# DLRM tower on one core: dense loads, direct pairs of tile 0 and bank copies of the last tile moved

### Which function is being tuned?

```python
e = jnp.stack([tbl_0[ids[:, 0]], ..., tbl_25[ids[:, 25]]], axis=1)     # 512 x 26 x 128
combined = jnp.concatenate([dense[:, None, :], e], axis=1)              # 512 x 27 x 128
inter = jnp.einsum('bnd,bmd->bnm', combined, combined)[:, triu_i, triu_j]   # 351 pairs
z = jnp.concatenate([dense, inter], axis=1)
h = jnp.concatenate([z, dense], axis=1)
h = jnp.maximum(h @ W_top1 + b_top1, 0.0)      # 607 -> 512
h = jnp.maximum(h @ W_top2 + b_top2, 0.0)      # 512 -> 256
y = h @ W_top3                                 # 256 -> 1
```

### What was edited?

Three edits. The two dense loads (256 KB each) are issued behind phase 3's table loads instead of behind those of phases 1 and 2, and ScalarE's copy of the transposed dense vectors into `feat_T` goes from phase 2 to phase 4. In tile 0 the direct pairs are transposed in the middle of Gram's first half, not behind it. For the last tile, group 2 is copied by ScalarE and not by VectorE, and ScalarE copies group 4 before the bias and ReLU of the tile ahead (`relu_1`), not behind it. (Code comments count groups from 0; the change's own title counts these two as 3 and 5.)

```diff
             load_part(1, 1)
-            sp.dma_start(dense_T[:, :, :], dense_t[:, :, :]).then_inc(dense_t_in, 16)
             load_part(2, 0)
             load_part(2, 1)
-            sp.dma_start(dense_sb[:, :, :], dense[:, :, :]).then_inc(dense_in, 16)
             load_part(3, 0)
             load_part(3, 1)
+            sp.dma_start(dense_T[:, :, :], dense_t[:, :, :]).then_inc(dense_t_in, 16)
+            sp.dma_start(dense_sb[:, :, :], dense[:, :, :]).then_inc(dense_in, 16)
...
-            def gram_half(t, a):
+            def gram_half(t, a, direct_at=None):
...
                 for q in range(GB):
+                    if q == direct_at:
+                        transpose_direct(t)
                     for half in range(GS // GH):
...
-                gram_half(t, 0)
-                transpose_direct(t)
+                gram_half(t, 0, GB // 2 if t == 0 else None)
                 if t == 0:
                     pe.wait_ge(onehot_copied, n_phase + 1)
+                else:
+                    transpose_direct(t)
                 gram_half(t, 1)
...
                 if t + 1 < nt:
-                    copy_bank0(t + 1, (0,))
-                    copy_bank0(t + 1, (2,))
+                    copy_bank0(t + 1, (0,) if t + 1 == nt - 1 else (0, 2))
                     direct_pairs(t + 1, 0, n_direct)
...
                 for k in groups:
-                    if k % 2 == 1 or t == 0 or (k == 4 and t < nt - 1):
+                    if k % 2 == 1 or t == 0 or k == (4 if t < nt - 1 else 2):
...
-                if v == 2:
+                if v == 4:
                     act.wait_ge(dense_t_in, 16)
                     nc.scalar.copy(in_gram_order(feat_T[:, :, :, 0].rearrange("d t p -> d (t p)")),
...
-                relu_1(t)
                 if t + 1 == nt - 1:
                     k = LAST_GROUPS[0]
                     act.wait_ge(bank_full[0], bank_use(t + 1, k) + 1)
                     copy_group(nc.scalar.copy, t + 1, k).then_inc(bank_copied[0], 1)
+                relu_1(t)
```

### Where does the old version spend its time?

How to read it: one execution, slowest core, us unless ns; L and a number is a source line. 1 busy time by engine, 2 the same in 40 slices (tenths; PEclk the granted TensorE clock), 3 DMA queues, 4 the chain that set the end, 5 groups by cost and what they waited for, 6 DMA issues and landing times.

```text
span 107.0 us, 2656 instructions
## 1 busy us (share of the span) xinstructions
PE 98.5 (92%) x984; PEld 85.5 (80%) x984; DVE 81.5 (76%) x311; ACT 57.9 (54%) x137; POOL 68.4 (64%) x78
## 2 busy tenths in 40 slices
PE   5988789999999999999939999999999995999991
PEld 4836658888888888888839999999989994897980
DVE  4998999999999789993783954979759579396021
ACT  4275999996984942622960256813577115382200
POOL 5777787777877777777777777777777773000000
PEclk9999999999999999999995999999999999999999
DMA  2999957968959992012222212212211221000000
GB/s 35 352 390 295 383 183 225 401 143 322 382 130 385 367 321 57 25 49 55 64 57 54 55 49 55 52 51 70 55 51 49 55 49 49 6 3 0 6 0 1
DMA packets 6189, 14.26 MB, mean 133 GB/s; under 512 B 1824, under 2 KB 2464, under 8 KB 6176
## 3 DMA queue, kind: packets, MB, share of 16 engines
q1 hardware_dynamic: 4128, 9.89, 27.0%
q0 software_dynamic: 2048, 4.20, 13.9%
HBM read 14.08 MB, written 0.00 MB: 132 GB/s over the span
## 4 chain that ended last, share of the span: by engine, by line
PE 77%; DVE 10%; DMA 6%; issue 3%; SPq 1%; ACT 0%; DVEq 0%; ACTq 0%
PE ps_gram L405 28%; PE ps_h L494 16%; PE ps_gram L437 12%; PE ps_feat L417 7%; DMA stage<-in_tables_onehot 6%; PE ps_h L521 5%; DVE onehot L558 4%; DVE pairs L292 3%; PE ps_h L478 2%; DVE tbl_lo L615 2%; PE ps_feat L494 2%; PE ps_feat L521 2%; PE ps_feat L424 1%; PE ps_feat L508 1%; PE ps_feat L478 0%
## 5 line engine op out<-in xcount | busy, mean ns | idle before, releaser
L378 POOL DMA_INDIRECT rows<-in_tbl,idx x36 | 37.9, 1053 | 11.0 <-issue 11.0
L378 POOL DMA_INDIRECT rows_direct<-in_tbl,idx x24 | 25.2, 1052 | 7.5 <-issue 7.0
L558 DVE TENSOR_SCALAR onehot<-stage,row_of 128x1024 fp32r<-128x1024 int16 (+1 forms) x44 | 26.2, 660 | 1.2 <-DMA stage<-in_tables_onehot 0.7
L405 PE MATMUL ps_gram<-onehot,tbl_hi 128*128 128x512 f32 x82 | 21.0, 401 | 1.1 <-ACT tbl_hi L696 0.9
L494 PE MATMUL ps_h<-pairs,w_sb 128*128 128x128 f32 x140 | 19.1, 288 | 2.0 <-DVE pairs L292 2.0
L405 PE MATMUL ps_gram<-onehot,tbl_lo 128*128 128x512 f32 x82 | 20.1, 393 | 0.6 <-DVE tbl_lo L615 0.6
L292 DVE COPY pairs<-ps_gram 27x80 f32<-27x80 f32 x64 | 14.9, 233 | 7.5 <-ACT pairs L721 6.5
L494 PEld LDWEIGHTS ps_h<-pairs,w_sb 128*128 128x128 f32 x140 | 17.7, 202 | 2.6 <-DVE pairs L292 2.2
L405 PEld LDWEIGHTS ps_gram<-onehot,tbl_hi 128*128 128x128 f32 x82 | 15.0, 188 | 5.2 <-ACT tbl_hi L696 1.3
L405 PEld LDWEIGHTS ps_gram<-onehot,tbl_lo 128*128 128x128 f32 x82 | 15.2, 188 | 4.5 <-DVE tbl_lo L615 1.3
L437 PE MATMUL ps_gram<-feat_T 128*59 128x40 f32 x512 | 15.5, 226 | 1.4 <-issue 1.3
(11 more groups left out here) (53 smaller groups left out, 88.2 us busy)
## 6 DMA issues: line engine op xcount, KB each, us to landing
stage<-in_tables_onehot SPq DMA_DIRECT2D x4, 768.0 KB, 5.0
stage<-in_tables_onehot SPq DMA_DIRECT2D x4, 512.0 KB, 6.3
w_sb<-in_w_sb SPq DMA_DIRECT2D x7, 256.0 KB, 5.6
stage<-in_tables_onehot SPq DMA_DIRECT2D x1, 640.0 KB, 4.1
rows<-in_tbl,idx POOLq DMA_INDIRECT x36, 3.3
w_sb<-in_W_top SPq DMA_DIRECT2D x1, 512.0 KB, 6.6
stage<-in_tables_onehot SPq DMA_DIRECT2D x1, 384.0 KB, 3.4
rows_direct<-in_tbl,idx POOLq DMA_INDIRECT x24, 4.9
```

What stands on the lines that cost most here:

```text
L378: pool.indirect_dma_start(fetched_rows(t, n), None, table[:, :], bass.IndirectOffsetOnAxis(ap=idx[:, c:c + 1], axis=0),).then_inc(rows_in[ ...
L405: last = nc.tensor.matmul(ps_onehot[:, v % 2, e, :], part_of(v, e + rest)[:, k * P:(k + 1) * P], onehot[:, (CHUNK_AT[v] + c) % n_ring, e, ...
L558: nc.vector.tensor_scalar(onehot_of(v, c), ids_of(v), row_of[:, c:c + 1], None, ALU.is_equal).then_inc(onehot_ready, 1)
```

### How fast was the old version?

| what | before |
|---|---|
| median of 3 runs | 108.59 us |
| the profiled execution's own time | 108.83 us |
| its span | 107.0 us |
| TensorE busy | 98.5 us (92%) |
| VectorE / ScalarE / GpSimd busy | 81.5 / 57.9 / 68.4 us |
| mean granted TensorE clock | 0.984 |
| chain that ended last: PE / DVE / DMA | 77% / 10% / 6% |
| PE idle before the high-part lookups (L405) | 1.1 us, 0.9 of it ended by ACT's cast L696 |

### Did it help?

Run time went down by 0.51%.

| | before | after |
|---|---|---|
| median of 20 runs each | 108.64 us | 107.70 us |
| lowest to highest | 107.38 to 110.15 | 107.27 to 108.27 |
| ratio, 95% interval | | 0.9949 (0.9925 to 0.9974) |
| the profiled execution's own time / its span | 108.83 / 107.0 us | 107.58 / 105.8 us |
| mean granted TensorE clock in it | 0.984 | 1.000 |

The change makes the kernel about 0.5% faster, less than half of the 1.2 us (1.1%) forecast. The medians differ by 0.94 us and the ratio says 0.55 us, because the ratio leaves out the slowest runs of before; both kernels' lowest runs are 0.11 us apart. So what went is the slow part of before's spread, not time from every run.

A forecast was written before the change was run, and what follows sets the result against it. TensorE, 92% busy, was taken to bound nearly all of the kernel. 0.8 us in the last tile plus 0.4 us kept of about 1.0 us upstream made 1.2 us off 108.59: 107.4 us, between 106.7 and 108.1.

The forecast's parts named there:

- The gathers cap the gain: Last tile: group 4's second gather lands at 88.15 us, TensorE took it at 88.57; only 0.4 us won upstream stays.
- Copy ahead of bias steps, 0.8 us: Last tile: ScalarE's copy of group 4 ahead of its bias steps lets Gram start about 0.8 us earlier.
- Tile 0, 0.55 us upstream: Tile 0: direct transposes hidden inside Gram's first half let VectorE's picks start about 0.55 us earlier.
- Dense loads, 0.3 to 0.5 us upstream: Stretch up to 11.31 us: dense loads leave it, shortening TensorE's 0.9 us idle for a cast by 0.3 to 0.5 us.
- The strongest rival: Last tile: clock falls as TensorE idles for group 4's rows, costing 1.7 us, 109.4 us; slower by over 1%: 0.06.

### Why the prediction missed the size

**Measured cause, outright.** Before, TensorE's clock fell from 2.4 to 1.2 GHz for some 3 us in half of the runs (38 of 75); the profile of before has this fall in tile 0, right behind TensorE's 1.98 us wait for VectorE's picks. Those runs took 108.89 us (median), the others 107.85 us. The change takes out most of that difference: its own falls are rarer (4 of 32) and cheaper (108.15 us), and at full clock it takes 107.75 us, 0.1 us less than before. At full clock the last tile's gathers hold both kernels alike. What makes the runs with a fall cheaper is mainly the new order of copies in the last tile: that edit alone brought the median to 107.89 us (ratio 0.9932, 0.9892 to 0.9972), with a fall in 6 of its 12 runs. The kernel before with nothing changed but 8 matmuls that fill the idle stretch took 107.70 us, with no fall in 12 runs, where before fell in 9 of 23 on the same chip: nearly all of the slow half goes with the idle stretch. One count speaks against a simple rule: with 13 matmuls there, 3 of 12 runs still had a fall somewhere.

**The gathers cap the gain (right).** The prediction had the last gathers of group 4 land at 88.15 us whatever TensorE wins upstream. They landed at 88.02, TensorE waited 0.97 us for them, and with one gather left out the changed kernel took 106.5 us at full clock (two runs), 1.25 us less.

**Copy ahead of bias steps, 0.8 us (the step that failed).** With ScalarE's copy of group 4 put ahead of its bias steps, Gram was to start 0.8 us earlier. The prediction took the 1.32 us gap in front of the last tile's Gram from before's profile and gave its 0.8 us to every run. That profile was of a run with a fallen clock (0.984), in which TensorE came late to group 4. At full clock TensorE waits for group 4's rows and the bias steps run inside that wait: Gram starts at 89.04 us with the old order (the kernel before with its idle filled by 8 matmuls) and at 89.02 with the new one. So the term is 0.8 us in the half with a fall and about 0 in the other. It also tells why a fall of 1.64 us ends as 1.23 us between these two profiles with the old order (Gram at 90.27 and 89.04 us): at full clock TensorE gives 1.00 us back by waiting for the rows, and with a fall the bare bias steps add 0.81 us. With the last tile's edit alone the runs with a fall went from 109.11 to 108.03 us and those at full clock from 107.91 to 107.66, less than the spread of those six runs (107.19 to 107.98). The prediction used the cap on the upstream gains, but not on this one, and started its sum at a median that lay between two groups of runs (108.59 us, between 107.85 and 108.89).

**Tile 0, 0.55 us upstream (too large, and worth little).** The prediction moved the transposes of the direct pairs into Gram's first half and let VectorE's picks start 0.55 us earlier. VectorE's first pick moved from 51.31 to 50.81 us, 0.50 us, which looks like the forecast, but 0.21 us of it was there when Gram's first half began. From that start to the first pick it was 2.93 us before and 2.64 after, so the edit gives 0.29 us; every profile of the experiments says the same (2.93 or 2.94 us without the edit, 2.64 or 2.65 with it). The first half with the transposes inside took 0.14 us longer than the two one after the other (2.38 and 2.24 us in the chain of waits), and the pick came 0.19 us behind the half's end where the prediction had next to nothing. With tile 0's edit alone runs with a fall took 108.57 us (before on that chip 109.11), runs at full clock 107.85 us (before 107.91): at full clock the gathers swallow it. What the edit may give besides is that TensorE's idle shrinks from 1.98 to 1.68 us, which the prediction did not count as a cure for the clock. Of runs with the 1.68 us idle 11 of 48 had a lowered mean clock (tile 0's edit alone 5 of 12, whole change 4 of 32, whole change with a gather less 2 of 4); of runs with the full idle 56 of 111. That the shorter idle makes falls rarer is possible but not shown: the difference rests on the first 20 runs of the whole change, which had none. The other 28 runs with the shorter idle had 11, and beside before on the same chips that is 5 of 12 against 15 of 29 and 4 of 12 against 14 of 23, within chance. Why the first 20 had none stays open.

**Dense loads, 0.3 to 0.5 us upstream (not shown).** Issued later, they were to shorten TensorE's 0.9 us wait for a cast at 11.31 us. In the profiled pair the wait in question shrank from 0.86 to 0.62 us and ended 0.09 us earlier (11.22 instead of 11.31). Alone, the edit gave a ratio of 1.0048 (1.0009 to 1.0086): no gain.

**The strongest rival (not seen).** It feared a fall of the clock at the new waits ahead of the last Gram, and 109.4 us. The waits came (0.97 and 0.51 us), and the clock was at 0.999 or above in all 20 first runs. Its price was near: 1.7 us against the 1.64 measured, though the ten matmuls it compared with (1.12 us) were another group's; the same ten take 1.38 us at full clock. Of the falls it described, the one at 55.3 us was the one to ask about: how often it happens.

Put together by the counts: before 0.51 x 108.89 + 0.49 x 107.85 = 108.38 us, after 0.125 x 108.15 + 0.875 x 107.75 = 107.80 us, a ratio of 0.9946 beside the 0.9949 measured. So close a match is partly luck: the counts are from other runs over several chips, and the two medians of 20 runs lie 0.94 us apart and not 0.58. The Trainium skill, "TensorE: Matmul & The Clock Gate", section "What's actually happening", says that the chip's watch on TensorE's activity runs free of the kernel's start, so that the same kernel can be caught at different points of it. The runs agree in so far as one kernel ran with and without a fall (38 and 37 of 75, 108.89 and 107.85 us); what decides it in a given run, none of them shows.

### What carries over to other kernels?

Before a gap in one profile is counted as gain, look whether that run stands for the others: set its time and granted clock beside all times of the kernel. Here 0.984 in the profile, and times of before that bunch at 107.9 and 109.0 (20 runs), said that half of the runs had another critical path. And if something at a fixed pace (here the gathers at 1.25 us apiece) ends close behind the path that is being shortened, cap each term of the sum with it, those at the very spot too.

### What did the runs show of the hardware that was not expected?

- TensorE's clock fell behind an idle stretch of 1.97 or 1.98 us in three profiled runs of four (before, the loads' edit alone, before with a gather less; not in the last tile's edit alone), and behind one of 1.68 us in two of four (tile 0's edit alone and the whole change once; not in the first profile of the whole change nor in the one with a gather less). By the mean clock half of the runs with the longer stretch had a fall (56 of 111). The cost was 1.64 us in the profiles of before, of tile 0's edit alone, of the loads' edit alone and of the whole change. With 8 matmuls in the stretch it fell in none of 12 runs; with 13, three of 12 had a fall, the place unknown.
- Waits of 0.97 and 0.51 us, 0.44 us of matmul between them, did not bring it down.
- The tables of phase 1, loaded by the same instructions, were ready for their cast anywhere from 8.0 to 9.8 us after the start; in the latest case TensorE's waits of 0.56 and 1.19 us were followed by a fall of the clock at 13 us. In another profile waits of 0.45 and 1.56 us at the same place were not.
